# First attention layer of a four-layer graph network: masked scores two to four heads ahead, another order on every engine, smaller bias loads

### What does this kernel compute?

```python
def layer0(x, adj, Wq, bq, Wk, bk, Wv, bv, Wo, bo, gamma, beta):   # 16 graphs, 512 nodes, 128 features, 4 heads of 32
    q, k, v = proj(Wq, bq), proj(Wk, bk), proj(Wv, bv)              # proj: (x @ W.T + b), split into heads
    attn = einsum('bhnd,bhmd->bhnm', q, k) * 32 ** -0.5
    attn = softmax(where(adj[:, None] == 0, -1e9, attn), axis=-1)
    out = einsum('bhnm,bhmd->bhnd', attn, v).transpose(0, 2, 1, 3).reshape(16, 512, 128)
    out = out @ Wo.T + bo
    return (out - mean(out)) * rsqrt(var(out) + 1e-5) * gamma + beta

def reference(x, adj, ...):
    x = x + layer0(relu(layernorm(x)), adj, ...)
    x = x + layer1(relu(layernorm(x)), adj, ...)   # additive graph attention, softmax over rows, elu
    x = x + layer2(relu(layernorm(x)), adj, ...)   # four kinds of edge, leaky, sigmoid, + bias
    return x + layer3(relu(layernorm(x)), adj, ...)  # additive graph attention, softmax over columns, elu
```

### What was edited?

In the first layer the masked scores run two to four heads ahead of the exponentials, and the other operations of a step stand in another order on all engines. The adjacency load is issued at the head of a step on GpSimd's queue, and x of batch 2 is loaded one step earlier. The bias rows are loaded once for each column (128 values a partition for each row, not 512) and read with a stride of zero over the four tiles. The setup waits for two loads of weights; the identity in bf16, the bias of layer 2 and the rows are loaded later. In the other layers several `if` blocks are split, which leaves their order as it was, and DVE's wait for kinds_ready stands inside choose.

```diff
@@ -164,6 +164,16 @@
         self.s, self.programs = s, programs
 
 
+def over_tiles(row):
+
+    return row.unsqueeze(1).broadcast_to([P, TILES, DIM])
+
+
+def by_tile(rows):
+
+    return rows.rearrange("p (t d) -> p t d", d=DIM)
+
+
 def layer0(nc, ctx, c, X, adj, adj_got, dram, w):
 
 
@@ -184,8 +194,8 @@
     prob = k.sb("prob", [P, 2, HEADS, NODES])
     k.at(72)
     probT = k.sb("probT", [P, 2, TILES, HEADS, 2 * P])
-    rows = k.sb("rows", [P, 4 * ROW])
-    bv, bo, gamma, beta = (rows[:, i * ROW:(i + 1) * ROW] for i in range(4))
+    rows = k.sb("rows", [P, 4 * DIM])
+    bv, bo, gamma, beta = (over_tiles(rows[:, i * DIM:(i + 1) * DIM]) for i in range(4))
     V = k.sb("v", [P, 2, TILES * DIM])
     h = k.sb("h", [P, ROW])
     hT = k.sb("hT", [P, NODES])
@@ -212,7 +222,7 @@
         psW = kb.ps("psW", [P, NODES])
 
     rows_got = k.sem("rows_got")
-    x_got = [k.sem(f"x_got{i}") for i in range(2)]
+    x_got = [k.sem(f"x_got{i}") for i in range(3)]
     stacked = {n: [k.sem(f"{n}_stacked{i}") for i in range(2)] for n in "qk"}
     names = ("masked h_ready hT_psum hT_ready q_psum qhi_ready qlo_ready k_psum khi_ready klo_ready v_psum "
              "v_ready score_psum score_ready exp_ready rtotal_ready spread_ready share_psum share_ready probT_psum probT_act "
@@ -220,16 +230,20 @@
     s = {n: k.sem(n) for n in names.split()}
 
     def on_sp(sp):
+        def load_x(b):
+            sp.dma_start(x_rows(X, b).rearrange("p (t c) -> p t c", c=DIM),
+                         dram["x"][b.n:b.n + 1, :, :].rearrange("b (t p) c -> p (b t) c", p=P)
+                         ).then_inc(x_got[b.n % 3], 16)
+
         def step(found):
             b0, b1 = found[0], found[1]
-            if b0:
-                sp.dma_start(x_rows(X, b0).rearrange("p (t c) -> p t c", c=DIM),
-                             dram["x"][b0.n:b0.n + 1, :, :].rearrange("b (t p) c -> p (b t) c", p=P)
-                             ).then_inc(x_got[b0.par], 16)
-                if b0.n == 0:
-                    sp.dma_start(rows[:], dram["rows"]).then_inc(rows_got, 16)
+            if b0 and b0.n != 2:
+                load_x(b0)
             if not b1:
                 return
+            if b1.n == 0:
+                load_x(Batch(2))
+                sp.dma_start(rows[:], dram["rows"]).then_inc(rows_got, 16)
             for name, dst, hi, lo, hi_rows, lo_row in (("q", qs, qhi, qlo, (0, 1), 2), ("k", ks, khi, klo, (0, 2), 1)):
                 sp.wait_ge(s[f"{name}hi_ready"], b1.n + 1)
                 if b1.n >= 2:
@@ -243,8 +257,24 @@
         return lambda t: step(found_at(t, LAGS))
 
     def on_pool(pool):
+        def load_adj(b):
+            if b.n >= 2:
+                pool.wait_ge(s["masked"], b.n - 1)
+            pool.dma_start(adj[:, b.par, :].rearrange("p (t m) -> p t m", m=NODES),
+                           dram["adj"][b.n:b.n + 1, :, :].rearrange("b (t p) m -> p (b t) m", p=P)
+                           ).then_inc(adj_got[b.par], 16)
+
         def step(found):
             b0, _, _, b3, b4 = found
+            if b4:
+                if b4.n == 0:
+                    pool.wait_ge(rows_got, 16)
+                post.on_pool(nc, pool, b4, s["yn_ready"], b4.n)
+            if b0:
+                if b0.n == 0:
+                    load_adj(b0)
+            if b0 and b0.n >= 1:
+                load_adj(b0)
             if b3:
                 pool.wait_ge(s["rtotal_ready"], b3.n + 1)
                 if b3.n >= 1:
@@ -252,32 +282,26 @@
                 nc.gpsimd.tensor_scalar(spread[:], rtotal[:].unsqueeze(3).broadcast_to([P, TILES, HEADS, HDIM]),
                                         1.0, 1.0, ALU.mult, ALU.mult).then_inc(s["spread_ready"], 1)
             if b4:
-                if b4.n == 0:
-                    pool.wait_ge(rows_got, 16)
-                post.on_pool(nc, pool, b4, s["yn_ready"], b4.n)
                 if b4.n >= 1:
                     pool.wait_ge(s["yg_ready"], b4.n)
                 post.apply_on_pool(nc, pool, yn, lambda t: y[:, t * DIM:(t + 1) * DIM], b4
                                    ).then_inc(s["yn_ready"], 1)
             if b4:
                 pool.wait_ge(s["yn_ready"], b4.n + 1)
-                nc.gpsimd.tensor_tensor(yg[:], yn[:], gamma, ALU.mult).then_inc(s["yg_ready"], 1)
+                nc.gpsimd.tensor_tensor(by_tile(yg[:]), by_tile(yn[:]), gamma, ALU.mult).then_inc(s["yg_ready"], 1)
+            if b4:
                 pool.wait_ge(s["yg_ready"], b4.n + 1)
-                nc.gpsimd.tensor_tensor(yb[:], yg[:], beta, ALU.add).then_inc(s["yb_ready"], 1)
-            if b0:
-                if b0.n >= 2:
-                    pool.wait_ge(s["masked"], b0.n - 1)
-                pool.dma_start(adj[:, b0.par, :].rearrange("p (t m) -> p t m", m=NODES),
-                               dram["adj"][b0.n:b0.n + 1, :, :].rearrange("b (t p) m -> p (b t) m", p=P)
-                               ).then_inc(adj_got[b0.par], 16)
-                norm.on_pool(nc, pool, b0, s["h_ready"], b0.n)
-                if b0.n >= 1:
-                    pool.wait_ge(s["hT_psum"], b0.n)
-                norm.apply_on_pool(nc, pool, h, x_tiles(X, b0), b0).then_inc(s["h_ready"], 1)
+                nc.gpsimd.tensor_tensor(by_tile(yb[:]), by_tile(yg[:]), beta, ALU.add).then_inc(s["yb_ready"], 1)
             if b4:
                 pool.wait_ge(s["yb_ready"], b4.n + 1)
                 nc.gpsimd.tensor_tensor(x_rows(X, b4), x_rows(X, b4), yb[:], ALU.add
                                         ).then_inc(s["x_updated"], 1)
+            if b0:
+                norm.on_pool(nc, pool, b0, s["h_ready"], b0.n)
+            if b0:
+                if b0.n >= 1:
+                    pool.wait_ge(s["hT_psum"], b0.n)
+                norm.apply_on_pool(nc, pool, h, x_tiles(X, b0), b0).then_inc(s["h_ready"], 1)
         return lambda t: step(found_at(t, LAGS + 1))
 
     def on_dve(dve):
@@ -327,7 +351,7 @@
             dve.wait_ge(s["v_psum"], b.n + 1)
             if b.n >= 2:
                 dve.wait_ge(s["pv_done"], 2 * (b.n - 1))
-            nc.vector.tensor_tensor(V[:, b.par, :], psW[:], bv, ALU.add).then_inc(s["v_ready"], 1)
+            nc.vector.tensor_tensor(by_tile(V[:, b.par, :]), by_tile(psW[:]), bv, ALU.add).then_inc(s["v_ready"], 1)
 
         def mask(b):
             dve.wait_ge(adj_got[b.par], 16 * (b.pair + 1))
@@ -340,55 +364,52 @@
             dve.wait_ge(s["proj_psum"], b.n + 1)
             if b.n >= 1:
                 dve.wait_ge(s["yn_ready"], b.n)
-            nc.vector.tensor_tensor(y[:], psW[:], bo, ALU.add).then_inc(s["y_ready"], 1)
+            nc.vector.tensor_tensor(by_tile(y[:]), by_tile(psW[:]), bo, ALU.add).then_inc(s["y_ready"], 1)
 
         def step(found):
             b0, b1, b2, b3 = found
-            if b0:
-                dve.wait_ge(x_got[b0.par], 16 * (b0.pair + 1))
-                norm.moments_of(nc, dve, x_tiles(X, b0), b0)
             masked_scores(b2, 0, 0)
             masked_scores(b2, 0, 1)
+            masked_scores(b2, 0, 2)
+            masked_scores(b2, 0, 3)
+            masked_scores(b2, 1, 0)
+            if b3 and b3.n < BATCH - 1:
+                reciprocals(b3)
+            masked_scores(b2, 1, 1)
+            masked_scores(b2, 1, 2)
+            evacuate(b2, 0, 1)
+            if b1:
+                low_half(b1, "q", qhi, qlo, w["bqs"][:, 0:1])
+            masked_scores(b2, 1, 3)
+            if b3:
+                divided(b3)
+            masked_scores(b2, 2, 0)
+            masked_scores(b2, 2, 1)
+            evacuate(b2, 1, 1)
+            if b1:
+                low_half(b1, "k", khi, klo, w["bk"][:, 0:1])
+            masked_scores(b2, 2, 2)
+            if b1:
+                mask(b1)
+            if b0:
+                dve.wait_ge(x_got[b0.n % 3], 16 * (b0.n // 3 + 1))
+                norm.moments_of(nc, dve, x_tiles(X, b0), b0)
+            masked_scores(b2, 2, 3)
+            evacuate(b2, 2, 1)
+            masked_scores(b2, 3, 0)
+            masked_scores(b2, 3, 1)
+            if b1:
+                values(b1)
             if b0:
                 norm.aggregates(nc, dve, b0)
-            masked_scores(b2, 0, 2)
-            if b3 and b3.n < BATCH - 1:
-                reciprocals(b3)
-            masked_scores(b2, 0, 3)
-            evacuate(b2, 0, 1)
-
-            masked_scores(b2, 1, 0)
-            if b1:
-                low_half(b1, "q", qhi, qlo, w["bqs"][:, 0:1])
-            masked_scores(b2, 1, 1)
-            masked_scores(b2, 1, 2)
-            if b3:
-                divided(b3)
-            masked_scores(b2, 1, 3)
-            evacuate(b2, 1, 1)
-
-            masked_scores(b2, 2, 0)
-            if b1:
-                low_half(b1, "k", khi, klo, w["bk"][:, 0:1])
-            masked_scores(b2, 2, 1)
-            if b1:
-                mask(b1)
-            masked_scores(b2, 2, 2)
-            if b1:
-                values(b1)
-            masked_scores(b2, 2, 3)
-            evacuate(b2, 2, 1)
-
```

(166 more changed lines are left out.)

5 lines of the change are left out of this document (1 added, 4 removed).

### What did one profiled run look like?

The page is one execution under the profiler, slowest core; times in us unless marked ns, Lnnn a source line. Parts: engine busy times, 40 slices in busy tenths (PEclk is TensorE's granted clock), DMA queues, the critical chain, the costliest instruction groups (busy, mean ns, idle before and its releaser), DMA issues. The chain is left out here.

```text
span 1062.9 us, 20697 instructions
## 1 busy us (share of the span) xinstructions
PE 880.7 (83%) x6118; PEld 676.5 (64%) x6148; DVE 790.6 (74%) x2348; ACT 772.1 (73%) x1685; POOL 652.0 (61%) x1012
## 2 busy tenths in 40 slices
PE   3688888888888888569997687989989899859887
PEld 1466556565555665348776566767767677648776
DVE  2578877878788877558786359888888897867884
ACT  1588888888888887569998447666666665378995
POOL 3114455555554424988996656776767767357994
PEclk9999999999999999779999899999999999979999
DMA  7876666677777741233443111211212111000112
GB/s 166 114 100 91 90 91 90 98 100 100 98 104 105 101 67 21 41 52 49 62 60 60 20 21 21 39 21 22 41 21 40 21 21 22 1 0 21 41 41 60
DMA packets 56894, 61.98 MB, mean 58 GB/s; under 512 B 3024, under 2 KB 43984, under 8 KB 56656
## 3 DMA queue, kind: packets, MB, share of 16 engines
q1 hardware_dynamic: 31440, 35.50, 21.5%
q0 software_dynamic: 25344, 25.17, 16.7%
HBM read 56.46 MB, written 4.19 MB: 57 GB/s over the span
## 5 line engine op out<-in xcount | busy, mean ns | idle before, releaser
L415 ACT ACTIVATE att_prob<-att_score,att_low 128x512 f32<-128x512 f32 x256 | 184.0, 720 | 67.3 <-DVE att_low L293 67.3
L507 PE MATMUL att_psT<-all_kept,att_prob 128*128 128x128 f32 x1024 | 162.8, 282 | 38.5 <-ACT att_prob L415 38.5
L507 PEld LDWEIGHTS att_psT<-all_kept,att_prob 128*128 128x128 f32 x1024 | 115.5, 141 | 104.3 <-ACT att_prob L415 81.6
L293 DVE CUSTOM_DVE_ANT_0 att_score<-att_psS,att_away 128x512 f32<-128x512 f32 x256 | 168.7, 676 | 0.4 <-issue 0.4
L1119 DVE COPY_PREDICATED kinds_chosen<-kinds_is_kind,kinds_psS 128x256 f32<-128x256 uint16 x384 | 135.2, 438 | 43.8 <-PE kinds_psS L1259 38.5
L492 PE MATMUL att_psS<-att_ks,att_qs 96*128 96x512 f32 x256 | 114.1, 476 | 14.3 <-DMA att_ks<-att_klo 8.1
L1257 PE MATMUL kinds_psS<-kinds_hhi,kinds_ahi 128*128 128x512 f32 x256 | 116.3, 454 | 2.5 <-DVE kinds_not_first L1152 1.7
L252 POOL TENSOR_SCALAR att_spread<-att_rtotal 128x512 f32<-128x512 f32 x16 | 10.0, 627 | 175.6 <-DVE att_rtotal L315 175.5
L424 ACT ACTIVATE att_probT<-att_psT 128x512 f32<-128x512 f32 x192 | 112.9, 588 | 4.1 <-PE att_psT L507 2.1
L1259 PE MATMUL kinds_psS<-kinds_hhi,kinds_alo 128*128 128x512 f32 x256 | 101.1, 395 | 0.0
L1258 PE MATMUL kinds_psS<-kinds_hlo,kinds_ahi 128*128 128x512 f32 x256 | 100.6, 393 | 0.0
(11 more groups left out here) (135 smaller groups left out, 2215.5 us busy)
## 6 DMA issues: line engine op xcount, KB each, us to landing
all_adj<-in_adj POOLq DMA_DIRECT2D x48, 512.0 KB, 5.7
att_qs<-att_qhi SPq DMA_DIRECT2D x32, 256.0 KB, 5.3
att_ks<-att_khi SPq DMA_DIRECT2D x32, 256.0 KB, 6.4
all_x<-in_x SPq DMA_DIRECT2D x16, 256.0 KB, 8.0
att_qs<-att_qlo SPq DMA_DIRECT2D x16, 256.0 KB, 6.8
att_ks<-att_klo SPq DMA_DIRECT2D x16, 256.0 KB, 8.0
out<-all_x SPq DMA_DIRECT2D x16, 256.0 KB, 2.3
att_rows<-in_rows SPq DMA_DIRECT2D x1, 1024.0 KB, 5.8
```

The lines of the kernel that those rows point to most:

```text
L293: nc.vector.tensor_tensor_reduce(score[:, hd, :], psS[:, hd, :], away[:, b.par, nt * NODES:(nt + 1) * NODES], 1.0, FAR, ALU.add, ALU.min, ...
L415: nc.scalar.activation(prob[:, g % 2, hd, :], score[:, hd, :], ACT.Exp, bias=low[:, g % 2, hd:hd + 1], scale=-1.0, accum_out=total[:, b.pa ...
L507: last = nc.tensor.transpose(psT[:, hd % 2, mt, :], prob[:, g % 2, hd, mt * P:(mt + 1) * P], c["ident"])
```

### How long did it take before?

| | |
|---|---|
| device time, median of 3 runs | 1064.58 us (1063.57 to 1065.47) |
| time of the profiled execution | 1064.67 us |
| its span | 1062.9 us |
| busy share of the span: PE, DVE, ACT, POOL | 83%, 74%, 73%, 61% |
| masked scores, L293, DVE, x256 | 168.7 us, 676 ns each |
| exponentials, L415, ACT, x256 | 184.0 us, 720 ns each, after 67.3 us idle for att_low (L293) |
| transposes, L507, PE, x1024 | 162.8 us, after 38.5 us idle for att_prob (L415) |
| DMA att_ks<-att_klo, issue to landing | 8.0 us |
| DMA att_rows<-in_rows | 1024.0 KB |

### What was predicted before the run?

The prediction took the first layer to be bound by hand-offs, with PE the next limit: 1,064.6 - 28 (batches) - 4 (start) = about 1,033 us, put at 1,035 for the hand-over to the second layer, range 1,017 to 1,058.

### Did it help?

Run time went down by 5.2%.

The changed kernel took 1008.95 us (median of 4 runs, 1007.28 to 1011.63) against 1064.51 us of the kernel before (4 runs): a ratio of 0.948, 95% interval 0.9458 to 0.9503. The profiled execution took 1007.28 us (span 1005.4 us).

The account below looks back on a forecast made before the run.

Parts of the forecast that it names:

- ACT's wait for masked scores should mostly go: First layer: ACT's wait on DVE, 45.9 us in 300 us or 3.7 us a batch, should mostly go.
- 1.8 us off a batch: First layer's batches: each 1.8 us shorter over about 15.5 batches, 28 us, with PE the next limit at 21.5 us.
- About 4 us at the start: Start: PE waits for two loads and not five, so about 4 us come off before the first scores.
- The other layers keep their order: Layers after the first: split conditions emit the same instructions, so no term was given for them.
- The stacked k has 1 us of slack: First layer: the stacked k lands only 1 us before the next batch's scores start, the strongest way to slower.
- The counter-case: First layer: late stacked k and paired transposes behind two psT buffers add half a microsecond a batch, 1,072 us; slower 0.13.

### Why the prediction had the direction right and the size too small

**Main cause of the outcome.** The kernel took 55.6 us less (1064.5 to 1009.0 us) mainly because the new orders of TensorE (PE), VectorE (DVE) and ScalarE (ACT) in the first layer fit each other, with up to three masked scores in hand. With those three orders put back and all else of the change kept, the kernel took 1048.8 us, so they hold 39.9 us. The other 16 us are the start (nearly 6 us), a collision of VectorE with GpSimd that is gone (8 us) and 2 us behind the first layer. For the 39.9 us two conditions are both needed. The lead: with all orders new and the lead of the masked scores held to one head, it took 1039.4 us. The fit: with ACT's order alone put back it took 1063.9 us and with PE's alone 1073.0 us (about 10 us of these because PE's clock fell now and then), although up to three masked scores stood ready in both; with one copy on ACT placed 1.1 us later it took 1030.5 us, and the trace shows that PE waited 1.2 us a batch for it and ACT 1.2 us for PE.

**"ACT's wait for masked scores should mostly go": right.** It fell from 67.3 to 24.7 us over the layer. It is half of the mechanism, though: the kernels with ACT's old order alone and with PE's old order alone have the lead and no gain, since another engine then waits instead. That the places of ACT's and PE's operations must fit each other is not in the prediction.

**"1.8 us off a batch": the term that failed.** The batch fell from 24.71 to 21.41 us, 3.3 us, or 47.0 us over the layer and not 28; that is 19 of the 26 us by which the sum fell short. With the three old orders put back a batch took 24.08 us, so they are worth 2.7 us a batch. No row gave the 1.8 us: the two waits named beside it were 3.7 and 2.4 us a batch. Two errors made the term small. First, the prediction took PE's busy time of a batch, 21.5 us, for a floor and then stopped 1 us short of it (24.3 - 1.8 = 22.5 us; the 24.3 us is a mean with the shorter first batches in it, and a steady batch took 24.71 us). It gave as the reason that PE still waits for psT, the two buffers that it transposes the exponentials into, but PE's idle time before transposes fell from 38.5 to 5.7 us in the whole layer, and PE went to 98% busy.

Second, the floor was no floor: PE was busy 66.16 of 75 us, 21.8 us of a batch of 24.71, and is busy 73.35 of 75 us, 20.9 us of one of 21.41, for the same matmuls; the whole batch is now shorter than PE's busy time was. A score matmul that stands alone is in the trace with 0.48 to 0.50 us, while four in a row took 1.18 us, 0.30 us each:

```profile
252.84 1.18 PE L492 MATMUL att_psS<-att_ks,att_qs 96*128 96x512 f32 x4
...
254.86 0.49 PE L492 MATMUL att_psS<-att_ks,att_qs 96*128 96x512 f32 x1
```

In the bunched order the group of scores fell from 114.1 to 94.6 us and that of the transposes from 162.8 to 147.9 us. The Trainium skill, TensorE: Matmul & The Clock Gate, section "Step-by-step: what each phase is for", says that the drain of one matmul overlaps the fill of the next and that a single one can't hide its drain; the traces agree in direction, with 0.48 us alone against 0.30 us in a row, though the profile models the ends of matmuls.

**The rest of a batch: missed.** With the old orders on PE, DVE and ACT but the rest of the change in, a batch took 24.08 us and not 24.71, some 9 us over the layer. In the kernel before, the mask on DVE (att_away, 2048 bf16 columns) took 1.68 us, since GpSimd's update of x was running; in the changed kernel GpSimd updates x elsewhere and the mask takes 0.69 us. ACT's exponential behind the mask had waited 0.91 us. With GpSimd's arithmetic in its old order too, but its issue of the adjacency load (0.84 us) still at the head of the step, the overlap shrank, the mask took 0.92 us, and a batch took 24.08 us too. Laid side by side, a batch of the kernel before and one of each of these two agree within 0.01 us at every exponential up to the mask; behind it the mask's extra 1.0 us leaves the kernel before 0.64 us late to the end of the batch, while an extra 0.23 us is absorbed. So the collision is what a batch lost. The Trainium skill, SBUF — State Buffer, section "🔬 SBUF: two separate sides", says that DVE in a two-port mode and GpSimd hold their shared ports as an exclusive lock for the whole instruction, and that the other blocks. The traces agree in that the mask ended 0.55 us after GpSimd's instruction in both kernels, wherever it had begun; that the mask runs in such a mode no run shows. The row of 1.68 us for a bf16 operation was in the profile before, and in the first batches, when GpSimd had no such work, the same operation took 0.69 us; the prediction did not ask why.

**"About 4 us at the start": right in kind, small.** The first scores came at 28.21 and not 33.76 us, 5.5 us earlier. PE's first matmul ran at 7.96 and not 12.29 us, 4.3 us earlier. The other 1.2 us the prediction did not have: the transposes of h follow that matmul by 1.1 and not 2.3 us, because PE no longer waits for the vectors that DVE derives from the weights. From the transposes to the scores it took 19.2 us both times. The transposes of h, before and after:

```profile
14.55 1.12 PE L537 MATMUL att_psW<-all_kept,att_h 128*128 128x128 f32 x4 [1.24 <-DVE all_u_row L1426]
```

```profile
9.06 1.08 PE L555 MATMUL att_psW<-all_kept,att_h 128*128 128x128 f32 x4
```

PE's old wait counted four loads; the fifth, of 1 MB, was only issued ahead of them on the same queue.

**"The other layers keep their order": not quite.** The time from the first to the last product of layer 2 went from 299.8 to 297.0 us, and it was 296.6 to 298.5 us in the traces of the six other kernels, which all keep that part of the change. About 1.1 us of it is the clock: in the kernel before the granted clock fell to 0.92 from 871 to 891 us, and the batch there took 20.1 us. The rest is 0.14 us a batch (18.95 to 18.81 us). In that layer DVE's wait for kinds_ready moved behind its norm, the only change of waits on that engine there, and GpSimd reads a smaller bias. Neither was run alone, so which of them it is stays open.

**"The stacked k has 1 us of slack": no loss seen.** No row of the steady part shows PE waiting for that DMA in the changed kernel, although its issue to landing went from 8.0 to 8.7 us; the 8.0 us that PE waits for it are those of the first batch.

**The counter-case, 1,072 us from the stacked k and from bunched transposes held up by two psT buffers,** did not come, as the 5.7 us of idle time before transposes show.

### What carries over to other kernels?

When three engines are each 79 to 88% busy and the waits are short and many, the hand-offs are the limit, and a joint order can bring the busiest to 98%, as it did here. But such an order can stand or fall as a whole: here it gained nothing with one engine's part of it left out, so a trial on one engine says little, and each operation's place should be checked against the one that waits for it (here a single copy was worth 21.6 us). Busy time of an engine is no floor where many of its operations stand alone, since bunching shortens it. Compare the duration of one instruction between stages: an operation 2.4 times as long as the same one elsewhere points at another engine's instruction beside it.

### What did the runs show of the hardware?

A DVE operation that another engine holds up is shown as busy, and not as waiting: the mask is a row of 1.68 us with no idle time before it, where it is 0.69 us undisturbed. It ran on for 0.55 us once GpSimd's instruction had ended, in two kernels with different overlap. With PE's old order and the others new, the granted clock of PE was 0.95 to 0.98 in stretches of 75 us where it was 1.00 in the changed kernel; PE was busy 64.1 to 64.4 us of such a stretch and not 73.4. With ACT's old order it was 0.98 with PE busy 65.7 us, while in the kernel before it was 1.00 with PE busy 65.8 to 66.2 us. A batch in which PE ran at the lower level for a while took 26.3 and not 24.7 us with PE's old order.
